# A block boundary of a two-layer kernel: unit table made amid the shared experts, two routed units loaded ahead of the boundary, last shared round reordered, two activation buffers

## The chip, the cores and the metric
The kernel runs on one core of one Trainium2 chip. TensorE (PE) multiplies, VectorE (DVE) and ScalarE (ACT) do the elementwise work, GpSimd (POOL) issues indirect DMAs, SyncE (SP) issues ordinary ones. The metric is the device time of one execution in microseconds. Three runs of the kernel before gave 1190.65, 1191.03 and 1192.99 us, so 1191.03 us is the median.

## The reference
The input has 2 x 2048 tokens of 256 numbers. All of it is float32.
```
x = x + layernorm(attention(layernorm(x)))      # gated attention unit, squared-relu scores
x = x + layernorm(ffn(layernorm(x)))
# ffn, T = 4096 tokens, 32 routed experts (inner size 128), top 6 of each token, and 2 shared experts
scores   = sigmoid(xf @ gate_weight.T)
topk_idx = top 6 of (scores + bias) within the best 4 of 8 groups
tw       = 2.5 * scores[topk_idx] / sum
routed   = sum over the chosen experts e: tw[e] * (silu(xf @ gu[e,:I].T) * (xf @ gu[e,I:].T)) @ dn[e].T
shared   = (silu(xf @ shared_gate_w.T) * (xf @ shared_up_w.T)) @ shared_down_w.T
```

## The kernel before
The program is three blocks of code, each ended by a barrier of all five engines. At such an end each engine's queue drains its engine (a DRAIN instruction) and reports, POOL's queue collects the reports and releases all.

The first block holds the attention, and at its end the two shared experts. Tokens go in 8 blocks of 512 (`NBLK`). Each matrix product in float32 is made of three passes on a high and a low part of each operand (`product`, L23 to L27), so each operand has to be split: ACT copies the high part, DVE subtracts it for the low one. For each block the router picks experts, DVE works out the row of each token and choice in a table by expert, and POOL scatters the normalised rows there, 6 scatters for each 128 tokens, 24 for a block (`scatter`, L452), about one in 1.27 us. Behind the last scatter POOL waits until all have landed (`landed`).

The shared experts run in 8 rounds, n = 0 to 7, each on one block. Round n, as PE's queue has it (L748 to L764): `shared_up(n + 1, 0)` (12 products of 512 columns, into the two banks of parity n + 1), `turn_shared(n + 2)` (8 transposes), `shared_down(n)` (24 products of 256 columns, into two banks), `shared_up(n + 1, 1)`. Between up and down lies a chain for each half h of the inner size: ACT's silu (`shared_silu`, L956), DVE's product (`shared_multiply`, L1366), ACT's high part (`split_act`, L964) and DVE's low part (`shared_split`, L1373). The pair of high and low has one buffer for each half (`act_pair`, in qT for h = 0 and kT for h = 1), so ACT's `split_act(n, h)` waits for the end of `shared_down(n - 1)` (semaphore `sh_ready`). ACT also normalises the rows of round n + 3 (`normalise_shared`, L935) and copies the result of down out of PSUM (`shared_out`, L969); the next up of that parity waits for this copy (`sh_taken`).

Behind the last round come, all within the first block, the unit table: DVE computes from the rows of each expert how the work falls into units of 384 rows of one expert (`units`, L1383 to L1411), PE turns two columns (`turn_units`, L729), and DVE casts the result to integers (L1413). Then the barrier.

The second block does the routed experts in some 80 units. SP reads each unit's expert and first row from the table into registers and issues two loads, the rows (`x_rows`, 480 KB, L1521) and the expert's weights (`w_raw`, 384 KB, L1532), into rings of 4 buffers. PE turns the rows (L1583), then runs up, and down for the unit before. ACT and DVE split rows, weights and activations. POOL scatters the results (L1554). The third block sums each token's six results, normalises and stores. The order of the work is written out by hand for each engine; waits are on semaphores.

## Time and profile before
| | |
|---|---|
| median of 3 runs | 1191.03 us |
| the profiled execution's own time | 1193.37 us |
| its span in the trace | 1191.5 us |
| mean granted PE clock in it | 0.974 of 2.4 GHz |
| PE busy | 1091.7 us, 92% |
| DVE, ACT, POOL busy | 764.0, 760.8, 552.4 us |
| first block, to the release of its barrier | 0 to 767.0 us |
| second block | 767.1 to 1109 us |
| third block | 1109 to 1191.5 us |

The span begins at the first recorded instruction; all stamps below are microseconds from there. The execution's own time is 1.9 us longer than its span. PEclk is the clock granted to TensorE: 1.00 is 2.4 GHz, 0.50 is 1.2 GHz. A row's square bracket tells how long the engine had been idle before the instruction, and what ended the wait.

### The profile page before, as it was taken

The page shows a single profiled execution, that of the slowest core. Times are in us where ns is not written, and L with a number is a line of the kernel's source. Part 1 is how long each engine was busy: PE and PEld are TensorE (multiplying, and loading weights), DVE is VectorE, ACT ScalarE, POOL GpSimd, SP SyncE. Part 2 cuts the span into 40 slices and gives each one's busy share as a digit, 9 for nine tenths or more (in the row PEclk, how much of TensorE's full clock was granted, in tenths as well). Part 3 has the DMA queues.
Part 4 walks back from the last instruction along what each step waited for, and adds up shares of the span by engine and source line. Part 5 has one row for each costly group of instructions (what it writes and reads, how often), then busy time and mean ns, then how long its engine had stood idle before and what let it go on. Part 6 is the DMA issues. An engine that isn't in the chain of part 4 may idle for free. (4 is left out here: it accounts for less than half of the span.)

```text
span 1191.5 us, 21741 instructions
## 1 busy us (share of the span) xinstructions
PE 1091.7 (92%) x5802; PEld 917.9 (77%) x5802; DVE 764.0 (64%) x2030; ACT 760.8 (64%) x1502; POOL 552.4 (46%) x660
## 2 busy tenths in 40 slices
PE   3999999998999999999999889589999999998586
PEld 3778888877887788888778777489999999998232
DVE  4962354655569743646455756268888888887397
ACT  3766646554657666475546466179999999998022
POOL 3300010453437015363624576337777777777254
PEclk9999999999999999999999999789999999999699
DMA  5457101032224494140312632289999999995797
GB/s 174 142 189 235 36 1 57 16 118 84 76 78 171 155 324 161 47 155 36 130 75 80 211 131 110 91 293 328 318 328 327 317 324 323 329 329 206 307 417 276
DMA packets 79615, 223.57 MB, mean 188 GB/s; under 512 B 13730, under 2 KB 35618, under 8 KB 76962
## 3 DMA queue, kind: packets, MB, share of 16 engines
q1 hardware_dynamic: 53042, 146.11, 36.7%
q0 software_dynamic: 20736, 62.94, 13.3%
q10 hardware_dynamic: 5776, 13.76, 3.0%
q8 instruction: 31, 0.51, 0.2%
q14 instruction: 30, 0.25, 0.1%
HBM read 143.08 MB, written 96.89 MB: 201 GB/s over the span
## 5 line engine op out<-in xcount | busy, mean ns | idle before, releaser
L1554 POOL DMA_INDIRECT y_scratch<-y_out,y_index x240 | 235.4, 981 | 110.9 <-ACT y_out L1656 61.7
L1143 DVE TENSOR_TENSOR s_pairs<-s_f,s_pairs 128x512 fp32r<-128x512 f32 x128 | 88.6, 692 | 218.4 <-ACT s_pairs L832 217.0
L25 PE MATMUL bank<-s_pairs,v_hi 128*128 128x512 f32 x512 | 206.3, 403 | 15.5 <-DVE s_pairs L1143 8.8
L452 POOL DMA_INDIRECT rows_scratch<-token_rows,row_index x168 | 172.2, 1025 | 87.2 <-issue 44.9
L27 PE MATMUL bank<-s_pairs,v_lo 128*128 128x512 f32 x512 | 202.4, 395 | 0.0
L26 PE MATMUL bank<-s_pairs,v_hi 128*128 128x512 f32 x512 | 201.3, 393 | 0.0
L826 ACT ACTIVATE s_f<-bank,last_bias 128x512 f32<-128x512 f32 x120 | 82.5, 687 | 181.0 <-PE bank L27 180.9
L25 PEld LDWEIGHTS bank<-s_pairs,v_hi 128*128 128x128 f32 x512 | 97.0, 190 | 41.5 <-issue 15.3
L25 PE MATMUL bank<-uT_hi,w_up_hi 128*128 128x384 f32 x320 | 116.3, 363 | 1.9 <-DVE w_up_lo L1696 1.2
L27 PEld LDWEIGHTS bank<-s_pairs,v_lo 128*128 128x128 f32 x512 | 96.8, 189 | 22.2
L26 PEld LDWEIGHTS bank<-s_pairs,v_hi 128*128 128x128 f32 x512 | 97.1, 190 | 19.8
L1656 ACT ACTIVATE y_out<-bank,y_weight 128x256 f32<-128x256 f32 x240 | 96.3, 472 | 20.3 <-PE bank L27 17.7
L27 PE MATMUL bank<-uT_hi,w_up_lo 128*128 128x384 f32 x320 | 108.4, 339 | 0.0
L26 PE MATMUL bank<-uT_lo,w_up_hi 128*128 128x384 f32 x320 | 108.3, 338 | 0.0
L1678 DVE TENSOR_TENSOR uT_lo<-bank,uT_hi 128x384 fp32r<-128x384 f32 x162 | 82.4, 549 | 13.7 <-ACT uT_hi L1631 13.6
L426 POOL TENSOR_SCALAR mv<-mv 128x2 f32<-128x2 f32 x16 | 3.9, 246 | 180.2 <-DVE mv L1162 179.5
L832 ACT ACTIVATE s_pairs<-s_f 128x512 fp32r<-128x512 f32 x128 | 80.9, 632 | 4.0
L829 ACT ACTIVATE s_f<-s_f 128x512 f32<-128x512 f32 x128 | 80.9, 632 | 4.1
L1780 PE MATMUL bank<-y_in,ident 128*128 128x512 f32 x128 | 60.9, 627 | 22.1 <-DMA y_in<-y_scratch 22.1
L1583 PE MATMUL bank<-ident,x_rows 128*128 128x128 f32 x486 | 67.6, 276 | 13.8 <-DMA x_rows<-rows_scratch 13.8
L1631 ACT ACTIVATE uT_hi<-bank 128x384 fp32r<-128x384 f32 x162 | 71.1, 499 | 10.8 <-PE bank L1583 10.6
L25 PE MATMUL bank<-w_down_hi,unit_pair_hi 128*128 128x256 f32 x240 | 67.6, 282 | 2.4 <-DVE unit_pair_lo L1711 2.4
(288 smaller groups left out, 2705.8 us busy)
## 6 DMA issues: line engine op xcount, KB each, us to landing
x_rows<-rows_scratch SPq DMA_DIRECT2D x81, 480.0 KB, 4.8
w_raw<-in_expert_w SPq DMA_DIRECT2D x81, 384.0 KB
y_in<-y_scratch SPq DMA_DIRECT2D x16, 1536.0 KB, 19.9
rows_scratch<-in_fill_rows SPq DMA_DIRECT2D x32, 480.0 KB, 11.7
u_scratch<-u_blk ACTq DMA_DIRECT2D x8, 1024.0 KB, 4.2
u_blk<-u_scratch SPq DMA_DIRECT2D x8, 1024.0 KB, 4.8
x_res<-in_x SPq DMA_DIRECT2D x9, 512.0 KB, 4.5
x_scratch<-x_res SPq DMA_DIRECT2D x8, 512.0 KB, 2.9
```

The lines of the kernel that those rows point to most:

```text
L25: pe.matmul(out, w[0], x[0], start=first, stop=False)
L26: pe.matmul(out, w[0], x[1], start=False, stop=False)
L27: return pe.matmul(out, w[1], x[0], start=False, stop=last)
L452: pool.indirect_dma_start(rows_dram, bass.IndirectOffsetOnAxis(ap=row_index[slot(B)][:, t, c:c + 1], axis=0), token_rows[slot(B)][:, t, :] ...
L826: act.activation(s, bank[4 + j % 2][:], ACT.Relu, bias=last_bias[:], scale=SCORE_SCALE).then_inc(Z["scores_taken"], 1)
L829: act.activation(s, s, ACT.Square).then_inc(Z["squared"], 1)
L832: act.activation(s_hi[j % 2], s, ACT.Copy).then_inc(Z["s_hi_ready"], 1)
L1143: dve.tensor_tensor(s_lo[j % 2], s_f32[:, j % 2, :], s_hi[j % 2].bitcast(F32), ALU.subtract).then_inc(Z["s_lo_ready"], 1)
L1554: pool.indirect_dma_start(y_dram, bass.IndirectOffsetOnAxis(ap=y_index[k][:, t:t + 1], axis=0), y_out[k][:, t, :], None).then_inc(M[scatte ...
L1631: act.activation(uT[k % 2][0][:, c, :], bank[4 + c][:, 0:N_UNIT], ACT.Copy).then_inc(M["x_hi"], 1)
L1656: act.activation(y_out[k][:, t, :], bank[6 + t // 2][:, t % 2 * D:(t % 2 + 1) * D], ACT.Copy, scale=y_weight[k][:, t:t + 1]).then_inc(M["y ...
L1678: dve.tensor_tensor(uT[k % 2][1][:, c, :], bank[4 + c][:, 0:N_UNIT], uT[k % 2][0][:, c, :].bitcast(F32), ALU.subtract).then_inc(M["x_lo"], 1)
```

## The change
1. **Table.** The first eight steps of the unit table (`units_before`) run on DVE at the end of round 4, the rest of the computation (`units`) at the end of round 5. `turn_units` on PE stands in round 6 behind `shared_up(7, 0)`, and the cast (`keep_units`) at the end of round 6, behind `shared_split(7, 1)`.
2. **Loads.** SP waits for the cast inside the first block, reads two units' entries, loads their weights (`first_w`, in the memory of `u_blk`), waits until all scatters have landed (`row_free`), and loads their rows (`first_rows`, in the memory of `o_w`). The routed block's rings use these buffers as their entries 0 and 1, and SP there begins with unit 2. Other tensors of that block are laid out in another order. Its first ACT and DVE work is now the split of unit 0's weights, then the split of its rows.
3. **Last round.** In round 6, PE does half of `shared_down(6)` (tiles 0 and 1) ahead of `shared_up(7, 1)` and half behind it, and ACT's `shared_out(6)` moves behind `split_act(7, 1)`.
4. **Activation buffers.** The pairs have two buffers, by the parity of n, and `split_act(n, h)` waits for `shared_down(n - 2)`.

```
@@ the first block's memory
-            act_pair = [[halves[h][s][:, 0:BLK] for s in range(2)] for h in range(2)]
+            act_pairs = [[[halves[h][s][:, at:at + BLK] for s in range(2)] for h in range(2)] for at in (0, L - BLK)]
+            first_w = over("first_w", [P, 2, DC + 1, 2 * I], F32, u_blk)
+            first_rows = [over(f"first_rows{k}", [P, UT, ROW], F32, o_w[k]) for k in range(2)]
@@ SP, end of the first block
                 sp.wait_ge(Z["filled"], 16 * (N_ROUTED + 1))
+                sp.wait_ge(Z["table_ready"], 1)
+                rows_ = []
+                for k in range(2):
+                    rows_.append(sp.value_load(unit_table[0:1, 1, k:k + 1], ...
+                    expert = sp.value_load(unit_table[0:1, 0, k:k + 1], min_val=0, max_val=N_ROUTED - 1)
+                    sp.dma_start(first_w[:, k], expert_w[bass.ds(expert, 1)].rearrange("e p c n -> p (e c) n")
+                                 ).then_inc(first_loaded[f"w_loaded{k}"], 16)
+                sp.wait_ge(Z["row_free"], TB * NBLK + AHEAD)
+                for k in range(2):
+                    sp.dma_start(first_rows[k][:], rows_dram[bass.ds(rows_[k], N_UNIT), :]
+                                 .rearrange("(p t) d -> p t d", p=P)).then_inc(first_loaded[f"rows_loaded{k}"], 16)
@@ PE, the rounds
                     turn_shared(n + 2)
-                    shared_down(n)
+                    if n == NBLK - 2:
+                        turn_units()
+                    shared_down(n, range(TB if n != NBLK - 2 else 2))
...
                     shared_up(n + 1, 1)
+                    if n == NBLK - 2:
+                        shared_down(n, range(2, TB))
...
-                turn_units()
@@ ACT
                     act.wait_ge(Z["product_ready"], 2 * n + h + 1 + AHEAD)
-                    if n > 0:
-                        act.wait_ge(Z["sh_ready"], n)
-                    act.activation(act_pair[h][0], act_f32[:, h, :], ACT.Copy).then_inc(Z["act_hi"], 1)
+                    if n > 1:
+                        act.wait_ge(Z["sh_ready"], n - 1)
+                    act.activation(act_pairs[n % 2][h][0], act_f32[:, h, :], ACT.Copy).then_inc(Z["act_hi"], 1)
...
-                    shared_out(n)
+                    if n != NBLK - 2:
+                        shared_out(n)
...
                     split_act(n + 1, 1)
+                    if n == NBLK - 2:
+                        shared_out(n)
@@ DVE
+                def keep_units():
                     dve.wait_ge(Z["units_turned"], 1)
-                    dve.tensor_copy(unit_table[0:1, :, :], turned_units[0:1, :, 0:LIST])
+                    dve.tensor_copy(unit_table[0:1, :, :], turned_units[0:1, :, 0:LIST]).then_inc(Z["table_ready"], 1)
...
+                    if n == 4:
+                        units_before()
+                    if n == 5:
+                        units()
                     if n == 6:
-                        units()
+                        keep_units()
@@ the routed block
+            w_raw = [first_w[:, 0], first_w[:, 1]] + [sb(f"w_raw{k}", [P, DC + 1, 2 * I])[:] for k in (2, 3)]
+            x_rows = [*first_rows, *[sb(f"x_rows{k}", [P, UT, ROW]) for k in (2, 3)]]
@@ SP
-                groups = more_groups(sp) + 1
-                with sp.Fori(0, groups) as m:
-                    for k in range(GROUP):
-                        load_unit(m * GROUP + k, k)
+                more = more_groups(sp)
+                with sp.Fori(0, more) as m:
+                    for k in range(2, GROUP + 2):
+                        load_unit(m * GROUP + k, k % GROUP)
+                for k in range(2, GROUP):
+                    load_unit(more * GROUP + k, k)
@@ ACT and DVE
-                take_x(0, 0, 0)
                 split_up(0, 0, 0)
                 split_down(0, 0, 0)
+                take_x(0, 0, 0)
```

PE's queue around the boundary before: the last three products of `shared_down(7)`, the table's transposes (`ident,unit_pair`), the branches of the block's end, and the first two units' transposes.
```order
L25 MATMUL bank<-uv_w_hi,kT_hi 128x256
L26 MATMUL bank<-uv_w_lo,kT_hi 128x256
L27 MATMUL bank<-uv_w_hi,kT_lo 128x256
L729 MATMUL bank<-ident,unit_pair 32x128 x2
L128 UNCONDITIONAL_BRANCH
L1574 UNCONDITIONAL_BRANCH
L1583 MATMUL bank<-ident,x_rows 128x128 x6
```
In the changed kernel the transposes stand earlier, between the last products of `shared_up(7, 0)` (`s_pairs,uv_w`) and the first of `shared_down(6)` (`uv_w,qT`), here in PE's queue of round 6:
```order
L25 MATMUL bank<-s_pairs,uv_w_hi 128x512
L26 MATMUL bank<-s_pairs,uv_w_hi 128x512
L27 MATMUL bank<-s_pairs,uv_w_lo 128x512
L748 MATMUL bank<-ident,unit_pair 32x128 x2
L25 MATMUL bank<-uv_w_hi,qT_hi 128x256
L26 MATMUL bank<-uv_w_lo,qT_hi 128x256
L27 MATMUL bank<-uv_w_hi,qT_lo 128x256
```
So nothing of the table is left behind `shared_down(7)`, and `shared_down(6)` has `turn_units` ahead of it.

SP's queue at the end of the first block before: the last loads of the residual, the branches, and the routed block's first reads of the table.
```order
L395 DMA x<-x_scratch 128x4x256
L128 UNCONDITIONAL_BRANCH
L1511 UNCONDITIONAL_BRANCH
L1508 TENSOR_LOAD more_units
L1508 ISA x2
L1536 UNCONDITIONAL_BRANCH
L1536 ISA
L1525 TENSOR_LOAD unit_table
```
And now, the part of it that is new (`first_rows_69` and `first_rows_70` are the two row buffers); the routed block's own first load behind it is that of unit 2:
```order
L415 TENSOR_LOAD unit_table
L415 ISA x2
L416 ISA
L416 DMA first_w<-in_expert_w 128x768
L420 ISA
L420 DMA first_rows_69<-rows_scratch 128x960
L420 ISA
L420 DMA first_rows_70<-rows_scratch 128x960
L131 UNCONDITIONAL_BRANCH
```
Four reads of the table and four loads moved ahead of SP's end of the block.

## Rows read from the trace of the kernel before

**Rows 1.** The stretches view: core, span, busy (instructions) of each engine, PEclk, DMA share, GB/s.
```profile
757.20:762.60 5.40, 5.35 (x24) 5.20 (x24) 3.64 (x19) 0.00 (x0) 1.15 (x1) 0.50 0.17 61
...
800.00:1100.00 300.00, 295.95 (x2036) 288.86 (x2034) 251.70 (x682) 276.46 (x682) 223.85 (x229) 1.00 0.92 314
```

**Rows 2.** Timeline of PE over the boundary: start, us, line, operation, [idle before, releaser].
```profile
757.25 0.55 PE L25 MATMUL bank<-uv_w_hi,qT_hi 128*128 128x256 f32 x1 [2.88 <-DVE kT_lo L1373]
...
762.64 0.96 PE L729 MATMUL bank<-ident,unit_pair 128*32 128x128 f32 x4
774.05 1.51 PE L1583 MATMUL bank<-ident,x_rows 128*128 128x128 f32 x6 [10.45 <-DMA x_rows<-rows_scratch]
778.95 1.51 PE L1583 MATMUL bank<-ident,x_rows 128*128 128x128 f32 x6 [3.39 <-DMA x_rows<-rows_scratch]
780.12 0.67 PE L25 MATMUL bank<-uT_hi,w_up_hi 128*128 128x384 f32 x1
...
784.00 0.82 PE L1583 MATMUL bank<-ident,x_rows 128*128 128x128 f32 x6
```

**Rows 3.** One line of the kernel, L128: the queues' ends of the attention block.
```profile
L128 POOLq EVENT_SEMAPHORE  x2: 17/17/17, 767.0 to 767.0; - x2
...
L128 POOLq DRAIN  x1: 6920/6920/6920, 760.0 to 760.0; - x1
...
L128 DVEq DRAIN  x1: 368/368/368, 763.7 to 763.7; - x1
```

**Rows 4.** One line of the kernel, L1459: the ends of the routed block.
```profile
L1459 POOLq DRAIN  x1: 2513/2513/2513, 1106.5 to 1106.5; - x1
```

**Rows 5.** One line of the kernel, L1728: the ends of the last block.
```profile
L1728 POOLq DRAIN  x1: 365/365/365, 1186.8 to 1186.8; - x1
...
L1728 ACTq DRAIN  x1: 14/14/14, 1191.3 to 1191.3; - x1
```

**Rows 6.** The page's costliest groups: form, count, busy us, mean ns, idle before, releaser.
```profile
L1583 PE MATMUL bank<-ident,x_rows 128*128 128x128 f32 x486 | 67.6, 276 | 13.8 <-DMA x_rows<-rows_scratch 13.8
```

**Rows 7.** Timeline of SP's queue: the routed block's first loads.
```profile
770.62 0.39 SPq L1521 DMA_DIRECT2D x_rows<-rows_scratch  x1
771.27 0.36 SPq L1532 DMA_DIRECT2D w_raw<-in_expert_w  x1
773.82 0.35 SPq L1521 DMA_DIRECT2D x_rows<-rows_scratch  x1
```

**Rows 8.** Timeline of ACT: shared round 4, and the routed block's start.
```profile
732.52 0.63 ACT L964 ACTIVATE qT_hi<-s_f 128x512 fp32r<-128x512 f32 x1 [2.18 <-PE bank L27]
...
767.19 0.20 ACT L1625 ACTIVATE warm<-ident 128x1 f32<-128x1 f32 x1 [3.35 <-PEq L128]
...
775.99 0.62 ACT L1635 ACTIVATE w_up_hi<-w_raw 128x512 fp32r<-128x512 f32 x1
776.51 0.41 ACT L1639 ACTIVATE w_down_hi<-w_raw 128x256 fp32r<-128x256 f32 x1
```

**Rows 9.** Timeline of PE: the gaps ahead of rounds 1 and 5.
```profile
689.24 0.47 PE L25 MATMUL bank<-xsT,uv_w_hi 128*128 128x512 f32 x1 [1.05 <-ACT shared L969]
...
695.12 0.36 PE L25 MATMUL bank<-uv_w_hi,qT_hi 128*128 128x256 f32 x1 [1.98 <-DVE kT_lo L1373]
...
736.23 0.47 PE L25 MATMUL bank<-xsT,uv_w_hi 128*128 128x512 f32 x1 [1.05 <-ACT shared L969]
```

**Rows 10.** Timeline of DVE: the table, and the first unit's split.
```profile
757.03 0.52 DVE L1383 TENSOR_TENSOR spare_table<-count,multiples 128x352 f32<-128x352 f32 x1
...
759.53 0.19 DVE L1396 TENSOR_TENSOR spare_table<-spare_table 128x32 f32<-128x32 f32 x1
...
760.51 0.15 DVE L1404 TENSOR_SCALAR unit_pair<-unit_pair 128x1 f32<-128x1 f32 x1
...
763.64 0.35 DVE L1413 CAST unit_table<-bank 1x194 int32<-1x194 f32 x1 [2.28 <-PE bank L729]
775.54 1.14 DVE L1678 TENSOR_TENSOR uT_lo<-bank,uT_hi 128x384 fp32r<-128x384 f32 x2 [11.55 <-ACT uT_hi L1631]
```

More of the change, by code:

```diff
@@ L126, in gau_moe_sandwich @@
         shared = tensor(whole, "shared", [P, NT, D])
+        first_loaded = {f"{what}_loaded{k}": sem(whole, f"first_{what}_loaded{k}") for what in ("rows", "w")
+                        for k in range(2)}
         with ExitStack() as attn:
@@ L245, in gau_moe_sandwich @@
                 rows0_loaded sh_loaded sh_hi sh_lo xs_normed xs_turned xs_hi xs_lo up_ready silu_ready
-                act_hi act_lo sh_ready table_step units_ready units_turned""".split()
+                act_hi act_lo sh_ready table_step units_ready units_turned table_ready""".split()
             ahead = """x_turned xT_hi_ready xT_lo_ready proj_taken v_lo_ready q_ready k_ready
@@ L713, in shared_up, with shared_down @@
                     last.then_inc(Z["up_ready"], 1)
-                def shared_down(n):
+                def shared_down(n, tiles_=range(TB)):
                     pe.wait_ge(Z["act_hi"], 2 * n + 2)
                     pe.wait_ge(Z["act_lo"], 2 * n + 2)
-                    for t in range(TB):
+                    for t in tiles_:
                         o = shared_bank(n, t // 2)[:, (t % 2) * D:(t % 2 + 1) * D]
                         for h in range(2):
-                            last = product(pe, o, [a[:, t * P:(t + 1) * P] for a in act_pair[h]],
+                            last = product(pe, o, [a[:, t * P:(t + 1) * P] for a in act_pairs[n % 2][h]],
                                            [w[h][:, DC, :] for w in sh_w], h == 0, h == 1)
-                    last.then_inc(Z["sh_ready"], 1)
+                    if tiles_.stop == TB:
+                        last.then_inc(Z["sh_ready"], 1)
                 def turn_units():
@@ L1466, in two_pairs @@
                 return [[sb(f"{name}_{h}{k}", shape, F32R) for h in ("hi", "lo")] for k in range(2)]
-            w_raw = [sb(f"w_raw{k}", [P, DC + 1, 2 * I]) for k in range(GROUP)]
-            x_rows = [sb(f"x_rows{k}", [P, UT, ROW]) for k in range(GROUP)]
+            Y_RING = GROUP
             w_up = two_pairs("w_up", [P, DC, 2 * I])
             w_down = two_pairs("w_down", [P, D])
-            Y_RING = GROUP
+            unit_pair = two_pairs("unit_pair", [P, N_UNIT])
+            sb("rows_hole", [P, (home[o_w[1].name] + EC * D * 4 - nc.sbuf_base) // 4])
+            uT = two_pairs("uT", [P, DC, N_UNIT])
+            y_out = [sb(f"y_out{k}", [P, UT, D]) for k in range(Y_RING)]
+            w_raw = [first_w[:, 0], first_w[:, 1]] + [sb(f"w_raw{k}", [P, DC + 1, 2 * I])[:] for k in (2, 3)]
+            x_rows = [*first_rows, *[sb(f"x_rows{k}", [P, UT, ROW]) for k in (2, 3)]]
+            unit_act = two("unit_act", [P, N_UNIT])
             meta = two("meta", [P, UT, 2])
@@ L1476, in gau_moe_sandwich @@
             y_weight = [sb(f"y_weight{k}", [P, UT]) for k in range(Y_RING)]
-            uT = two_pairs("uT", [P, DC, N_UNIT])
-            unit_act = two("unit_act", [P, N_UNIT])
-            unit_pair = two_pairs("unit_pair", [P, N_UNIT])
-            y_out = [sb(f"y_out{k}", [P, UT, D]) for k in range(Y_RING)]
             warm = sb("warm", [P, 1])
+            assert nc.sbuf_base <= home[u_blk.name] and home[o_w[0].name] >= home[unit_pair[1][1].name] + N_UNIT * 4
             ready = """x_hi x_lo up_hi silu_ready act_hi warmed""".split()
-            ready += [f"{what}_loaded{k}" for what in ("rows", "w") for k in range(GROUP)]
+            ready += [f"{what}_loaded{k}" for what in ("rows", "w") for k in (2, 3)]
             ahead = """y_free placed x_turned x_kept up_lo down_hi down_lo up_ready product_ready act_lo
```

35 lines of the change are left out of this document (21 added, 14 removed).

## The prediction
> **What bounds the kernel now.** I read the page's first two parts, then the stretches, then PE's timeline over the boundary, then what ended each queue's block, last the gaps inside the shared rounds. In the routed stage PE is busy 295.95 of 300 us, the DMA engines 0.92 of the time, at the full clock [rows 1], so there PE sets the pace, and a stage that starts earlier ends earlier by as much. The chain of waits is short here and says nothing of the boundary. PE's timeline does: the last `shared_down` starts at 757.25 after 2.88 us of waiting, the table's transposes run at 762.64, and then PE stands for 10.45 us until the first rows land, turns them at 774.05, stands 3.39 us for the second unit's rows, turns those at 778.95 and starts the first `up` at 780.12 [rows 2]. That start is my clock for the change: what it gains, the kernel gains.
>
> The 10.45 us are two pieces. The barrier is released at 767.0 [rows 3] and ACT works at 767.19 [rows 8]. SP issues the first rows 3.6 us later, at 770.62 [rows 7], and they land 3.43 us after that (774.05). What releases the barrier is not the table: DVE's queue is done at 763.7 + 0.37 = 764.05, but POOL's own drain starts at 760.0, when the last scatter has landed, and lasts 6.92 us [rows 3]. At the end of the routed block the same drain, behind the same kind of scatters, takes 2.51 us [rows 4]; at the end of the last block, behind ordinary work, 0.37 us, though ACT's queue is done 4 us later [rows 5]. Everything turns on this 6.92.
>
> **The change part by part.**
>
> *Rounds and buffers.* ACT's high part at 732.52 waited 2.18 us for `shared_down(4)` [rows 8]; behind it stood normalise (four activations) and `shared_out`, and for that PE waited 1.05 us at 736.23 [rows 9]. With two buffers the first two run during down, and the 1.05 us go. The like gap of 1.05 at 689.24 goes too, but behind it PE waits 1.98 us for DVE at 695.12 [rows 9], which nothing here makes earlier, so that one returns nothing. Rounds 1 to 3 have routing work of the last block in ACT's way, not down. Gain 1.05 us; bounds 0 and 2.1 us (both gaps).
>
> *Table.* It costs DVE 760.51 + 0.15 - 757.03 = 3.6 us up to the ready columns. The first eight steps (759.53 - 757.03 = 2.5 us [rows 10]) delay round 6's product, on which `shared_up(6, 1)` waits; between the two ups PE has down (at the full clock half of the 5.4 us that it takes at 0.50 [rows 1], 2.7 us) and 8 transposes, more than 2.5 us, so nothing. The rest up to the columns (1.13 us) now stands between DVE's low part and `turn_units`, and PE waits for it: +1.1 us, and the transposes +0.5 (half of the 0.96 of rows 2, taken at 0.50 clock [rows 1]). Below it cannot cost less than the transposes, 0.5.
>
> *Last round.* Half of `shared_down(6)` (1.4 us) moves behind `shared_up(7, 1)`, into the 2.88 us that PE waited: -1.4. Sum over these: -1.05 + 1.6 - 1.4 = -0.9, so `shared_down(7)` starts at 756.4. With only 1.5 us of idling before it, I expect it at the full clock: 2.7 us instead of 5.4. So PE is done at 759.1, ACT's last copy (taken as long as DVE's two splits of [rows 10], 1.1 us) at 760.2. At the low level again: 761.8 and 762.9. These times matter only if POOL's drain lets them.
>
> *Cast and SP's chain.* The cast follows the low part of round 7, ends at 756.4 + 0.35 = 756.7. SP reads two entries and issues weights; such a pair of reads takes 773.82 - 771.27 - 0.36 = 2.2 us [rows 7]. Weights 0 at 758.9, weights 1 at 761.4, rows 0 at 762.1 (the scatters have landed at 760.0; POOL's pace and start are as before), rows 1 at 762.7, SP done at 763.1. Rows 0 land 3.43 us behind their issue: 765.5. Bounds: 764.5 with quick reads, 767 if both weights hold them up.
>
> *Boundary.* Its release is the last of SP (763.1), ACT (760.2) and POOL's drain, whose end the trace gives only in bounds: 762.5 (760.0 + 2.51) and 766.9 (760.0 + 6.92). The 6.92 might be POOL's own work, but the drain ends 2.9 us behind DVE's queue's end, close to the 2.51 us with all others quiet. I take the reading that it stretches while the others work: then it ends 2.5 to 2.9 us after the last of them, here by 763.2, and the release is at 763.2.
>
> By the Trainium skill (Perfetto Trace Analysis, section Sequencer-only Instruction), the profile shows of a DRAIN only its execution, not its wait for semaphores. By that, the trace agrees: the drain of [rows 5] does not hold the wait for ACT; and it speaks against my reading, for the first rival. The skill's page SBUF — State Buffer (section Who interferes with whom) has DVE and GpSimd block each other on a shared port, the later one until the first is done. That would be one way for my reading; no row shows it for a drain.
>
> *First units.* Unit 0: turned at 765.5 (rows). ACT split its weights meanwhile. From turn to DVE's last low part of it took 775.54 + 1.14 - 774.05 = 2.63 us, then PE may turn unit 1, whose rows are there, and 1.17 us later (780.12 - 778.95) `up` starts: 765.5 + 2.6 + 0.1 + 1.2 = 769.4. In place of 780.12, that is 10.7 us. The moved loads leave SP free to issue unit 2 at 763.2 + 3.6 = 766.8; PE wants it behind the first `up`, which at the low clock takes 784.00 - 780.12 = 3.9 us [rows 2], at 773.3: covered, where the second load of before took 5.1 us. Unit 3, 3.2 us behind (773.82 - 770.62), is covered likewise. The clock will be low at the start as before, since PE still stands for 6 us; where it recovers may shift by 2 us, worth 1 us either way. The order of ACT's splits costs nothing where rows come last. The other layout of buffers I cost at nothing: nothing in the stage's rows depends on a place.
>
> Sum for the profiled execution: 1193.37 - 10.7 = 1182.7. The median before is 2.3 us lower than that execution; 1191.03 - 10.7 = **1180.3 us**.
>
> **The rivals.**
>
> *The drain is POOL's own, 6.9 us.* For it: its start is tied to the scatters and 0.37 us in [rows 5] shows no waiting. Against: 2.51 us at the other boundary. Then the release stays at 767.0 and what goes is SP's chain behind it. Unit 0 is turned at 767.15; but ACT now has 0.2 + 0.52 + 0.41 us of warming and weights ahead of the rows [rows 8], so they start at 768.4, DVE ends its two splits some 2 us later (a copy of ACT's, then the 1.14 us of [rows 10]), PE turns unit 1 at 770.4, `up` at 771.6: gain 8.5, 1182.5 us.
>
> *The drain is stretched by the new loads.* Four transfers (1.7 MB) are now in flight at the boundary, where none was; if the drain runs until they land (767) and then its 2.5 us, the release is at 769.5, `up` 4.5 us later as in the first rival: gain 6.1, 1184.9 us.
>
> *The change does not do what it says:* if SP's new part starts only when the engines are done anyway (a queue in front of it, or the wait for scatters much later than 760.0), all four loads land as before. The drain bounds the release then, 767, the gain is under 2 us: 1190.
>
> *Slower.* In the routed loop two of the four buffers of rows and weights lie at other places, and SP's loop begins at entry 2. DMA is at 0.92 [rows 1]; if each unit's load got longer, PE would wait for rows in each of about 79 units, where before it waits for none but the first two (13.8 us in all for `x_rows` [rows 6], which are the 10.45 and 3.39). From 10.7 / 79 = 0.14 us a unit it eats the gain; at 0.2 us the time is 1191.03 - 10.7 + 15.8 = 1196.1 us. Nothing in the profile speaks for it; against it, the transfers have the same sizes and order.
>
> **How the numbers follow.** My forecast 42%, POOL's own drain 35%, stretched by loads 12%, not what it says 4%, slower 3%; 4% for an even shorter boundary (rows 0 at 764.5, a clock that recovers early: 1178). The forecast's own range is 1178.8 to 1182. The range for 8 in 10 runs from 1178.4, the early bound, to 1185.4, past the third case. About 2.4 us, 0.2%, is what a measurement tells from no change: the first three cases and the short one are all beyond it, 93%; within 0.2% lies the fourth, 4%; slower 3%.
>
> **What would show it.** POOL's drain at the first block's end: about 3 us and a release near 763 (forecast), 6.9 and 767 (first rival), over 9 (second). The gap at 736 is gone, one of 1 to 1.5 us stands ahead of `turn_units`, `shared_down(7)` starts near 756.4 and takes 2.7 us. SP's weights go out at 759 and rows at 762, the first `up` starts at 769.4. PE's waits for rows in the routed stage, 13.8 us before, should be nearly only the first. It would be wrong altogether if PE waited for rows in later units, or if its busy time in 300 us of the stage fell below 295.

## The result and the profile after

The changed kernel takes 1186.12 us (median of 13 runs, 1184.06 to 1189.14), the kernel before on the same chips 1193.45 us (13 runs, 1190.65 to 1195.85). The ratio is 0.994, with a 95% interval of 0.993 to 0.9951: it is faster by 7.3 us, 0.6%, with bounds of 5.8 and 8.4 us. I forecast 1180.3 us and a gain of 10.7 us; the range for 8 in 10 runs ended at 1185.4 us, 0.7 us below the measured time. The three runs shown at first had a median of 1191.03, 2.4 us below that of the thirteen. The profiled execution after took 1188.21 us with a span of 1186.4.

PE's timeline over the boundary (start, us, line, operation, [idle before, releaser]), to be read beside [rows 2]:

```profile
748.94 0.62 PE L748 MATMUL bank<-ident,unit_pair 128*32 128x128 f32 x4 [1.10 <-DVE unit_pair L1436]
...
756.82 0.36 PE L25 MATMUL bank<-uv_w_hi,qT_hi 128*128 128x256 f32 x1 [1.48 <-DVE kT_lo L1398]
...
768.07 1.51 PE L1628 MATMUL bank<-ident,first_rows 128*128 128x128 f32 x6 [8.19 <-PEq L131]
770.95 1.51 PE L1628 MATMUL bank<-ident,first_rows 128*128 128x128 f32 x6 [1.37 <-DVE uT_lo L1723]
772.12 0.67 PE L25 MATMUL bank<-uT_hi,w_up_hi 128*128 128x384 f32 x1
...
775.01 0.82 PE L1628 MATMUL bank<-ident,x_rows 128*128 128x128 f32 x6
```

The wait ahead of the table's transposes is 1.10 us, the last `shared_down` starts at 756.82 behind 1.48 us of waiting, the first unit's rows are turned at 768.07, and the first `up` starts at 772.12 where it started at 780.12. The stretches (core, span, busy and instructions of each engine, PEclk, DMA share, GB/s), beside [rows 1]:

```profile
757.20:762.60 5.40, 2.68 (x23) 2.48 (x22) 0.00 (x0) 1.09 (x2) 1.28 (x2) 1.00 0.61 205
764.00:774.00 10.00, 4.56 (x19) 4.22 (x20) 3.48 (x8) 3.51 (x8) 0.00 (x0) 0.52 0.29 101
```

PE now has `shared_down` at the full clock. It runs from 756.82 to 757.20 + 2.68 = 759.88, 3.1 us, where it took 5.5 us before (757.25 to 762.72). Who ends the attention block, beside [rows 3] (line L131 now; start in us behind the length in ns):

```profile
L131 POOLq EVENT_SEMAPHORE  x2: 17/17/17, 767.6 to 767.7; - x2
L131 DVEq DRAIN  x1: 984/984/984, 756.0 to 756.0; - x1
...
L131 ACTq DRAIN  x1: 1112/1112/1112, 759.9 to 759.9; - x1
L131 POOLq DRAIN  x1: 6920/6920/6920, 760.6 to 760.6; - x1
L131 SPq DRAIN  x1: 122/122/122, 761.8 to 761.8; - x1
```

DVE's queue is done at 757.0, ACT's at 761.0, SP's at 761.9, and the block ends at 767.6, with POOL's drain, which takes 6920 ns as before, to the nanosecond. SP's loads are out long before that:

```profile
758.62 2.12 SPq L416 DMA_DIRECT2D first_w<-in_expert_w  x2
760.93 0.85 SPq L420 DMA_DIRECT2D first_rows<-rows_scratch  x2
```

The weights go out from 758.62, the rows from 760.93 to 761.78, yet nobody uses them before 767.6. So PE waits for the boundary ("<-PEq L131"), and in the timeline above no longer for a load: of the 13.8 us for rows [rows 6] nothing is left. The gap of 1.05 us at 736 [rows 9] is gone. The routed block ends as before with POOL's drain, beside [rows 4]:

```profile
L1497 POOLq EVENT_SEMAPHORE  x2: 17/17/17, 1104.0 to 1104.1; - x2
...
L1497 POOLq DRAIN  x1: 2513/2513/2513, 1101.4 to 1101.4; - x1
```

### The profile page after: what moved, and what is told of

Same layout as the page of the kernel before. It is cut to its first block and busy times, and to the rows that moved or that the text cites. A ratio compares the mean times of both kernels' runs of the same rounds, so it can differ in the third digit from the quotient of the medians.

```text
span 1186.4 us, 21724 instructions
## 1 busy us (share of the span) xinstructions
PE 1088.7 (92%) x5802; PEld 916.2 (77%) x5802; DVE 763.4 (64%) x2030; ACT 761.5 (64%) x1502; POOL 552.7 (47%) x660
## 5 line engine op out<-in xcount | busy, mean ns | idle before, releaser
L1599 POOL DMA_INDIRECT y_scratch<-y_out,y_index x240 | 237.9, 991 | 103.0 <-ACT y_out L1701 53.8
L1701 ACT ACTIVATE y_out<-bank,y_weight 128x256 f32<-128x256 f32 x240 | 96.2, 472 | 20.4 <-PE bank L27 17.4
L25 PEld LDWEIGHTS bank<-uT_hi,w_up_hi 128*128 128x128 f32 x320 | 60.4, 189 | 12.0 <-issue 9.4
```

Of the source, the lines that this page charges most:

```text
L25: pe.matmul(out, w[0], x[0], start=first, stop=False)
L1599: pool.indirect_dma_start(y_dram, bass.IndirectOffsetOnAxis(ap=y_index[k][:, t:t + 1], axis=0), y_out[k][:, t, :], None).then_inc(M[scatte ...
L1701: act.activation(y_out[k][:, t, :], bank[6 + t // 2][:, t % 2 * D:(t % 2 + 1) * D], ACT.Copy, scale=y_weight[k][:, t:t + 1]).then_inc(M["y ...
```

## The experiments

One measure serves for all of them: how long after the end of POOL's last scatter in the attention block the first `up` starts. It leaves out that in single executions the whole attention block ends up to 5 us earlier or later (POOL's last scatter ends between 754.95 and 760.17 in the profiles of this study), which moves POOL, PE and DVE together. It is itself a reading of one execution. "Before" and "two buffers alone" differ by 1.4 us in it and not in their medians; this lies wholly in how long the second unit's rows took behind the first's (first unit's transposes to second unit's: 4.90 and 3.41 us). So it is good to some 1.5 us where PE waits for the second unit's rows, as in those two kernels. The medians come from separate comparisons, in which the kernel before took 1193.16 to 1194.11 us; each ratio below is to the kernel before in the same comparison.

| kernel | last scatter ends | first up | between | median us |
|---|---|---|---|---|
| before | 758.38 | 780.12 | 21.74 | 1193.45 |
| two buffers alone | 759.56 | 779.89 | 20.33 | 1193.34 |
| loads put behind | 756.06 | 775.73 | 19.67 | 1192.36 |
| changed | 758.79 | 772.12 | 13.33 | 1186.12 |
| changed, last round as before | 759.15 | 772.35 | 13.20 | 1185.32 |
| before, SP waits for scatters | 758.35 | 778.28 | 19.93 | 1190.41 |
| changed, SP waits for scatters | 756.78 | 768.31 | 11.53 | 1182.95 |
| the same again | 754.95 | 766.46 | 11.51 | 1182.15 |
| the same, one more drain | 759.10 | 769.97 | 10.87 | 1182.73 |
| the same, five more drains | 756.82 | 767.29 | 10.47 | 1182.77 |

**Loads put behind the boundary.** One part undone:

```diff
 # attention block, SP
-sp.wait_ge(Z["table_ready"], 1)
-... (reads of the table, loads of first_w and first_rows)
 # routed block, SP, ahead of its loop
+for k in range(2):
+    row, expert = value_load(...), value_load(...)
+    sp.dma_start(first_rows[k][:], rows_dram[bass.ds(row, N_UNIT), :] ...)
+    sp.dma_start(first_w[:, k], expert_w[bass.ds(expert, 1)] ...)
```

> The changed kernel, with one part undone: SP issues the loads of units 0 and 1 (rows, then weights, each behind its two reads) at the start of the routed block instead of ahead of it. Table, rounds, buffers and their places, and SP's loop from unit 2 on stay. Theory 1 (the loads ahead are the whole of the boundary's gain): POOL's drain 6.92 us and release near 767.5 as before; rows 0 are issued 3.6 us later and land near 774.6, rows 1 near 779, the first up starts at 779.5 to 780.5 in place of 772.1, and the time is 1193 to 1194.5 us. Theory 2 (the other places of the buffers or the turned loop slow every routed unit): besides, the stretch from the third unit's transposes to the last unit's stays near the changed kernel's 311.3 us and not near the 307.3 us of the kernel before, and the time is 1196 to 1198 us. Theory 3 (the 4 us between those two are one execution's chance): the stretch lies at 307 to 310 us.

Measured: 1192.36 us (10 runs), ratio to before 0.9991 (0.9978 to 1.0004). With the loads behind, nearly nothing of the gain is left, though the table is early, the rounds are in the new order and the two buffers are there. The early table is needed all the same: SP waits for its cast before it can load a unit. PE's timeline of this kernel:

```profile
770.86 1.51 PE L1625 MATMUL bank<-ident,first_rows 128*128 128x128 f32 x6 [13.70 <-DMA first_rows<-rows_scratch]
774.57 1.51 PE L1625 MATMUL bank<-ident,first_rows 128*128 128x128 f32 x6 [2.19 <-DVE uT_lo L1720]
775.73 0.67 PE L25 MATMUL bank<-uT_hi,w_up_hi 128*128 128x384 f32 x1
```

PE waits 13.70 us, again for the rows, which land 6.2 us behind the boundary's end (764.7). So the loads ahead carry 19.67 - 13.33 = 6.3 us, and by the medians 1192.36 - 1186.12 = 6.2 us. Theory 1 has the cause right and the time 0.6 us too high: the first `up` comes 11.0 us behind the boundary's end, I had written 12 to 13. SP issues the first rows 2.5 us behind it (767.18), not 3.6 as in [rows 7]. POOL's drain is as long without loads in flight, so they do not stretch it:

```profile
L131 POOLq DRAIN  x1: 6920/6920/6920, 757.7 to 757.7; - x1
```

Theory 2 falls on the time, and the stretch from the third unit's transposes to the last unit's is 310.1 us, between the two; more on it below.

**Two buffers alone**, on the kernel before:

```diff
-act_pair = [[halves[h][s][:, 0:BLK] for s in range(2)] for h in range(2)]
+act_pairs = [[[halves[h][s][:, at:at + BLK] ...] ...] for at in (0, L - BLK)]
-if n > 0:
-    act.wait_ge(Z["sh_ready"], n)
+if n > 1:
+    act.wait_ge(Z["sh_ready"], n - 1)
```

> The kernel before, with one part of the change alone: two activation buffers in the shared rounds. Theory 1 (the gap goes and nothing takes its place): PE's gap of 1.05 us ahead of round 5 (at 736.2) is gone, the last shared down starts 1 us earlier (756.2), but the boundary's release stays with POOL's drain, which starts at 760.0 as before, so the time is that of the kernel before, 1193.5, within 0.3 us. Theory 2 (the release follows PE): the time falls by 1 us to 1192.4.

Measured: 1193.34 us (10 runs), ratio 1.0 (0.9983 to 1.0017). PE has no gap of over 1 us between 725 and 745 any more, and the median has not moved, but its interval is 2 us wide either way and cannot tell theory 1 from the 1 us of theory 2. The trace can: the last `shared_down` starts 2.4 us ahead of the end of POOL's last scatter (757.17) in place of 1.1, and the boundary's end stays with POOL's drain, which takes 6920 ns again and ends 8.5 us behind the last scatter (at 768.1), as before. That is theory 1.

**The last shared round as before**, on the changed kernel:

```diff
-shared_down(n, range(TB if n != NBLK - 2 else 2))
+shared_down(n)
 shared_up(n + 1, 1)
-if n == NBLK - 2:
-    shared_down(n, range(2, TB))
 # and ACT's shared_out(n) ahead of its shared_silu(n + 1, 1) in every round
```

> The changed kernel with the reordering of the last shared round undone: shared down of round 6 stands whole ahead of the second up of round 7, and ACT takes its output ahead of the silu. Table, buffers and loads ahead stay. Theory 1 (what PE, ACT, DVE and SP save ahead of the boundary lies beside POOL's drain): the last shared down starts 1 to 1.5 us later than the changed kernel's (seen from POOL's last scatter), the release stays 8.73 us behind POOL's last scatter, and the time is 1186.1 us within 0.7. Theory 2 (the last round's end sets the release or SP's loads): the time rises by 1 us or more, to 1187.2 or above.

Measured: 1185.32 us (4 runs), ratio to before 0.993 (0.9912 to 0.9947). PE waits 2.89 us again ahead of the last `shared_down`, where the changed kernel waits 1.48, so the reordering does save PE the 1.4 us:

```profile
758.47 0.36 PE L25 MATMUL bank<-uv_w_hi,qT_hi 128*128 128x256 f32 x1 [2.89 <-DVE kT_lo L1393]
...
772.35 0.67 PE L25 MATMUL bank<-uT_hi,w_up_hi 128*128 128x384 f32 x1
```

But the first `up` does not come later: 13.20 us behind the last scatter instead of 13.33. Even SP, whose drain starts at 763.4 here, 1.6 us later, is done long before POOL (767.8). What is saved ahead of the boundary lies beside POOL's drain: theory 1. The median is 0.8 us below the changed kernel's, where I had allowed 0.7; the interval of the ratio is 4 us wide, so it says nothing against this.

**SP waits for the last scatters in POOL's place**, at the ends of both blocks, on the changed kernel:

```diff
 # POOL, attention block
-if stop == TB * CHOICES:
+if stop == TB * CHOICES and B < NBLK - 1:
     landed(B, TB - 1)
 # SP, ahead of the rows
-sp.wait_ge(Z["row_free"], TB * NBLK + AHEAD)
+sp.wait_ge(Z["row_free"], TB * NBLK - 1 + AHEAD)
+sp.wait_ge(Z["scattered1"], 16 * CHOICES * (TB // 2) * NBLK)
 # routed block: from POOL's end to SP's
 for k in range(GROUP):
-    pool.wait_ge(M[scattered[k]], 16 * UT * (more + 1))
+    sp.wait_ge(M[scattered[k]], 16 * UT * (more + 1))
+    settled(sp)
```

> The changed kernel, but POOL no longer waits for its last scatters to land, at the end of the attention block and at the end of the routed block; SP waits for the same semaphores in its place, so POOL's drain can start when its last scatter has been issued. Theory 1 (the drain is POOL's own work of fixed length): the drains stay 6.92 and 2.51 us and start 1.8 us earlier (758.8) and 1.7 us earlier; release at 765.7, first up near 770.3, and the time falls by 3 to 3.5 us to about 1182.8. Theory 2 (the drain has to wait for scatters in flight, or its end is tied to the last scatter): the drains get longer by what they start earlier, 8.7 and 4.2 us, both releases stay, and the time is 1186 us.

Measured: 1182.95 us (4 runs), ratio to before 0.9906 (0.9881 to 0.9931). POOL's last scatter, and the block's end:

```profile
755.82 0.96 POOL L471 DMA_INDIRECT rows_scratch<-last_rows,row_index  x1 [0.30 <-issue]
```

```profile
L131 POOLq EVENT_SEMAPHORE  x2: 17/17/17, 763.8 to 763.8; - x2
L131 POOLq DRAIN  x1: 11493/11493/11493, 752.2 to 752.2; - x1
```

The drain's row is longer than I wrote for either theory, 11493 ns, since POOL's queue came to it at 752.2 with scatters still to be worked off; the last of them ends at 755.82 + 0.96 = 756.78, and the drain at 752.2 + 11.49 = 763.7. That is 6.9 us behind the last scatter, where it was 8.7: the 1.8 us for which POOL waited for the landing are gone, and the 6.9 us are not. The first `up` comes 11.53 us behind the last scatter, not 13.33. At the routed block's end the drain's end moves from 4.2 to 2.7 us behind the last scatter:

```profile
L1498 POOLq DRAIN  x1: 6169/6169/6169, 1092.2 to 1092.2; - x1
```

The last scatter ends at 1095.68 and the drain at 1092.2 + 6.17 = 1098.4. Together 1.8 + 1.5 = 3.3 us, and the medians give 3.2: theory 1. These four runs (to 1183.65) lie below all of the changed kernel's (from 1184.06); of six later ones, reported below, two do not. By the Trainium skill (Perfetto Trace Analysis, section DMA Instruction — SWDGE (GPSIMD)), such a row of POOL's ends when the descriptors are written, not when the data has moved; the trace agrees: in the changed kernel the last scatter's row ends at 758.79 and the wait for its landing at 760.6, and this is the wait that the edit takes out of POOL's queue.

**The same on the kernel before.**

> The kernel before, with that alone: SP waits for the last scatters of the attention block and of the routed block in place of POOL. Theory 1 (POOL's drain is its own work and sets both releases, with or without the change): its end moves from 8.7 to 6.9 us behind the last scatter at the first boundary, to about 765.3 where DVE's end at 764.05 does not yet hold it, and from 4.2 to 2.7 us at the second; the time falls by 3 us, to about 1190.2. Theory 2 (the gain that the changed kernel showed from this edit needs its loads ahead, since here SP's own chain of reads and loads stands behind the release or DVE's table holds it): the first boundary gives nothing, the time falls by 1.5 us at most, to 1191.7.

Measured: 1190.41 us (10 runs), ratio 0.9964 (0.9951 to 0.9977), 3.0 us below 1193.45 and 3.7 below the 1194.1 of its own comparison. The interval of the ratio is a gain of 2.7 to 5.9 us, so the 1.5 us of theory 2 are excluded. The ends of its attention block:

```profile
L128 POOLq EVENT_SEMAPHORE  x2: 17/17/17, 765.3 to 765.4; - x2
L128 POOLq DRAIN  x1: 11772/11772/11772, 753.5 to 753.5; - x1
...
L128 ACTq DRAIN  x1: 1112/1112/1112, 762.7 to 762.7; - x1
L128 DVEq DRAIN  x1: 370/370/370, 763.6 to 763.6; - x1
```

The block ends at 765.3, with POOL again (DVE is done at 764.0): theory 1. In this form, too, the change is worth 7.5 us (1190.41 - 1182.95) to 8.3 us (1190.41 - 1182.15) by the medians, and 6.1 to 6.9 us by the ratios. That is as much as without it, within the noise.

**What the drain is.** Four kernels look at it. Drains were added ahead of the last 24 scatters, behind the 12th of them, and in the routed block:

```diff
 scatter(NBLK - 2, 8, ALL)
-scatter(NBLK - 1, 0, ALL)
+pool.drain()
+scatter(NBLK - 1, 0, 12)
+pool.drain()
+scatter(NBLK - 1, 12, ALL)
 # routed block, behind the scatters of units 0 and 1
+pool.drain()
```

> The changed kernel with three drains of POOL's added: ahead of the last block's 24 scatters, after the 12th of them, and in the routed block behind the scatters of units 0 and 1. Its time means little; the lengths of the drains are what is looked at. Theory 1 (the length depends on what POOL ran since its last drain; ordinary operations and 168 scatters in the attention block, scatters alone in the routed one): the first drain takes about 6.9 us, the second and the one at the block's end, behind 12 scatters each, about 2.5 us. Theory 2 (the length grows with the scatters still known to the queue): the one behind 6 scatters in the routed block takes well under 2.5 us, and those of the attention block grow from one to the next. Theory 3 (it belongs to the block's end, for example to code that is fetched there): the added ones take under 1 us, those at the ends stay 6.92 and 2.51.

The first took 4965 ns. The second, and the one at the block's end:

```profile
L522 POOLq DRAIN  x1: 6614/6614/6614, 737.9 to 737.9; - x1
```

```profile
L131 POOLq DRAIN  x1: 1024/1024/1024, 762.9 to 762.9; - x1
```

The second starts with scatters still in the queue and ends 2.1 us behind the last of them (742.49); the one at the end takes 1.02 us instead of 6.92; the one behind 6 scatters in the routed block ends 3.4 us behind the last of them, and the one at that block's end takes 2020 ns. So an added drain takes work away from the one at the end, against theory 3, but the lengths fit neither 1 nor 2: 6 scatters cost more than 12. Its one run took 1186.42 us.

Then a small fill behind the last scatter, on the kernel in which SP waits:

```diff
 scatter(NBLK - 1, 0, ALL)
+pool.memset(norm_tmp[:, 0, :], 0.0)
```

> The same kernel (SP waits in POOL's place, 1182.95 us), with one small fill of a 128x4 tile by POOL behind the last of the attention block's scatters, ahead of the drain. Theory 1 (the wait belongs to whatever POOL runs next behind scatters, the drain is only the first to show it): the fill starts or ends some 4 to 7 us behind the last scatter, and the drain behind it is under 1 us; release unchanged within 0.3 us. Theory 2 (only a drain waits for it): the fill takes 0.2 to 0.3 us at its place, and the drain ends 6.9 us behind the last scatter or 6.9 us behind the fill.

```profile
756.80 0.12 POOL L522 MEMSET norm_tmp<- 128x4 f32 x1
```

```profile
L131 POOLq EVENT_SEMAPHORE  x2: 17/17/17, 763.9 to 764.0; - x2
L131 POOLq DRAIN  x1: 11577/11577/11577, 752.3 to 752.3; - x1
```

The fill runs at once, in 0.12 us, directly behind the last scatter, and the drain ends at 752.3 + 11.58 = 763.9, 6.9 us behind the fill: theory 2. Ordinary work of POOL's does not wait for whatever the drain waits for. Its one run took 1183.93 us.

Then drains where POOL idles anyway, first five (ahead of the first `post_rstd` of the blocks of tokens, the last at 660), then only that last one, 54 scatters ahead of the end:

```diff
+pool.drain()
 post_rstd(B, 0)
```

> The changed kernel with SP waiting for the last scatters in POOL's place at both blocks' ends (1182.95 us), and with further drains of POOL's in the attention block, where POOL idles 8 us and more ahead of the first statistics of a block of tokens (L444), the last of them near 675; behind that one 54 scatters follow. The drain at the block's end took until 6.91 us behind the last scatter without them. Theory 1 (the drain works off something that scatters and ordinary operations leave since the last drain): each added drain but the first is short, for 24 scatters about a seventh of 6.9 us or some 1 us, the one at the end takes 2 to 3 us behind the last scatter, the release comes 4 us earlier if SP and ACT (their own ends near 762) let it, that is at 762 to 763, and the time is 1179.5 to 1180.5 us. Theory 2 (a drain behind ordinary operations and scatters has a fixed price of 5 to 7 us, whatever their number): each added drain takes 5 to 7 us in POOL's idle time, the last stays 6.9 us behind the last scatter, and the time is 1183 us, or later where an added drain outlasts POOL's idle time.

> The changed kernel with SP waiting in POOL's place (1182.95 us), and one further drain of POOL's alone, in its idle time near 660 to 675, ahead of the last 54 scatters. With five added drains the last one took 4.48 us behind the last scatter instead of 6.91. Theory 1 (its length depends on what came since the drain before it): 4.48 us again, the release 2.4 us earlier, rows of unit 0 then hold the first up (1.0 us earlier), the time is 1182 us. Theory 2 (it depends on the number of all drains or scatters before): another length, between 4.5 and 6.9 us, and the time is 1182 to 1183 us.

Measured: 1182.77 us (4 runs) with five, ratio to before 0.9919 (0.9897 to 0.9942), and 1182.73 us (6 runs) with one, ratio 0.991 (0.9888 to 0.9931). With one:

```profile
L131 POOLq EVENT_SEMAPHORE  x2: 17/17/17, 763.6 to 763.7; - x2
L131 POOLq DRAIN  x1: 8994/8994/8994, 754.6 to 754.6; - x1
```

```profile
765.92 1.51 PE L1631 MATMUL bank<-ident,first_rows 128*128 128x128 f32 x6 [5.78 <-DMA first_rows<-rows_scratch]
...
769.97 0.67 PE L25 MATMUL bank<-uT_hi,w_up_hi 128*128 128x384 f32 x1
```

With five added drains neither theory came true: the last drain ended 4.48 us behind the last scatter, not 2 to 3 and not 6.9, and the time is 1182.77 us, not near 1180. With one it ends at 754.6 + 8.99 = 763.6, 4.49 us behind the last scatter (759.10), as with five. So what came since the drain before decides its length and not the number of drains, theory 1 of the one added drain. But a count of scatters does not give it: the five added ones ended 2.3, 6.7, 5.1, 2.5 and 6.0 us behind their last scatters, with 18, 48, 24, 24 and 24 scatters since the drain before. The rule stays open.

What matters here is another thing: the release is 2.4 us earlier, and the rows of unit 0 hold PE now ("<-DMA first_rows"), so that only 0.7 and 1.1 us of it reach the first `up`; the medians cannot tell these kernels from the one without the added drains.

**The pace of the routed stage.** In the profiles of before and after, the gain was 9.0 us at the third unit's transposes (784.00 and 775.01), but 5.0 us at the block's end. Two questions: is that the new layout, and what is the pace? From the first of the 240 scatters of the routed block to the last (their starts), the profiled executions took 314.75, 317.53 and 316.19 us with the places of before (before, two buffers alone, SP waiting), and 318.72, 317.56, 315.97, 317.52 and 316.44 us with the new ones (after, loads behind, last round as before, and SP waiting twice). The two profiles that I compared are the shortest and the longest of these. The means are 316.2 and 317.2 us; a difference of 1 us between the layouts can't be told from chance, one of 4 us is not there. (The kernels with added drains or the fill took 316.2 to 318.1 us.)

To see what bounds the stage, one of the three products of each routed `down` was left out (its output is then not the full product):

```diff
-last = product(pe, bank[6 + b][...], [unit_pair slices], [w_down pair])
+pe.matmul(o, w[0], w_down[k % 2][0][:], start=True, stop=False)
+last = pe.matmul(o, w[0], w_down[k % 2][1][:], start=False, stop=True)
```

> The changed kernel with one of the three products left out of every routed down (the low part of the activations times the high part of the weights), which takes PE about 0.28 x 3 = 0.8 us less a unit and leaves all other engines' work as it is. Theory 1 (PE sets the pace of the routed stage, as the forecast took it): the stretch from the third unit's transposes to the last unit's falls from 311 us towards 78 x 3.1 = 245 us, or to what ACT with 0.93 of the time busy allows, 290 us, and POOL's scatters follow. Theory 2 (POOL's scatters, 0.96 us and 0.30 us between two, are as tight a bound): the 240 scatters still take 240 x 1.27 to 1.33 = 305 to 318 us from the first to the last, the end of the routed block moves by less than 14 us, and POOL has no waits for y_out from the first tens of units on instead of from unit 40.

Two stretches of the changed kernel, and then the same of this one:

```profile
800.00:925.00 125.00, 123.54 (x843) 119.74 (x843) 103.35 (x281) 114.57 (x282) 90.26 (x94) 1.00 0.94 322
950.00:1075.00 125.00, 123.61 (x856) 121.12 (x855) 104.74 (x286) 115.21 (x285) 96.23 (x95) 1.00 0.94 323
```

```profile
800.00:925.00 125.00, 118.50 (x768) 111.17 (x766) 105.34 (x287) 118.26 (x288) 93.20 (x96) 1.00 0.95 327
950.00:1075.00 125.00, 119.80 (x777) 112.58 (x776) 107.08 (x291) 119.09 (x291) 95.40 (x97) 1.00 0.95 329
```

PE has 856 matmuls in the second stretch of the changed kernel and 777 here, nearly a tenth less for as many units (95 and 97 scatters), and yet its row says 123.6 and 119.8 busy us: the busy time falls far less than the work. The stretch from the first scatter to the last falls only from 318.7 to 311.2 us, that from the third unit's transposes to the last unit's from 311.3 to 303.4 us, not towards 245 or 290; the one run took 1181.32 us. That is theory 2. In the second stretch of the changed kernel POOL has 96.2 us of scatters and 0.30 us ahead of each of 95, together 124.7 of 125 us. From unit 40 on it never waits for an output, in either kernel, and the last 120 scatters take 156.9 and 153.3 us. In the first 40 units it does wait, 0.4 to 1.8 us in every eight units here, where I had it waiting no more; there ACT (118.3 of 125 us busy here) stands as near to its limit, and which of the two holds the stage there I can't say. The kernel of three added drains says something of these 40 units: its drain in the routed block set POOL back, POOL waited for no output from there on, and its 240 scatters took 317.8 us, as in the others.

One rival is left. The DMA engines are busy 0.94 to 0.95 of these stretches, and POOL's rows may be long because the transfers behind them are slow: at their shortest, a scatter every 1.26 us, the 240 would take 302 us and not 311 to 319. The run with a product left out points the same way: 3.6 of its 7.5 us lie in the last 120 scatters, where POOL waits for nothing in either kernel, since fewer of its scatters are slow. So POOL's rows are not a fixed price, and no run here separates POOL's own work from the DMA engines.

The faster kernel once more:

> The changed kernel with SP waiting for the last scatters in POOL's place, once more, for the time of its faster form over more runs and for another look at the routed stage. If the first runs hold: 1182.9 us within 0.7; drains until 6.91 and 2.7 us behind the last scatters; and if the differences between the routed stages of single executions are chance, the 240 scatters take between 315 and 319 us from the first to the last.

Measured: 1182.15 us (6 runs, 1179.85 to 1186.91), ratio to before 0.9913 (0.9888 to 0.9939), its first scatter to its last 316.44 us, its first `up` 11.51 us behind POOL's last scatter. Its drains end 6.9 and 2.7 us behind the last scatters, as expected. The boundary is repeated to 0.02 us, but two of the six runs (1184.57 and 1186.91) lie among the changed kernel's. All ten runs of this form have a median of 1182.95 us, 3.2 us below the changed kernel's, and the rows of the two boundaries carry that it is faster, more than the runs by themselves.

## Why the forecast missed

*Direction and place: right.* The gain sits where I put it, at the first `up`, and it comes from the loads ahead: 6.3 us of it go with them.

*The rounds, the table, the last round: right, and worth what the boundary lets them be.* The wait of 1.1 us ahead of `turn_units` is there (1.10), the last `shared_down` starts at 756.82 (756.4 forecast), at the full clock and in 3.1 us (2.7), the cast ends near 757, the weights go out at 758.6 (758.9) and the rows at 760.9 (762.1). ACT is done at 761.0 (760.2). I had written that these times matter only if POOL's drain lets them, and it does not: neither undoing the last round nor the two buffers alone moved the boundary's end as seen from the last scatter.

*The boundary: wrong, the step that failed.* The step is the one that sized POOL's drain. I read the 6.92 us of POOL's drain [rows 3] as stretched by the work of the others, since it ended 2.9 us behind DVE and a drain elsewhere took 2.51 us [rows 4]. DVE's queue now ends 7.1 us earlier and the drain is 6920 ns still. It is POOL's own, as the first rival had it, to which I gave 35%: the release is at 767.6 and not at 763.2. Nor is it stretched by the new loads, the second rival: with the loads behind it is 6920 ns too. The first rival's times came out nearly: seen from POOL's last scatter (758.38 in the profile of before), it had the first `up` at 771.6 - 758.38 = 13.2 us, measured 13.33; the forecast had 11.0. A row at hand spoke against my reading: the last block's drain took 0.37 us though ACT worked on for 4 us [rows 5], so other engines' work did not stretch that one, which followed ordinary work and no scatters. What spoke for my reading was that the drain's end lay near the end of DVE's queue plus 2.5 us, and that was a coincidence. Why the same drain takes 6.92 us at this boundary and 2.51 at the next stays open. The statement of the Trainium skill that I set against my reading (Perfetto Trace Analysis, section Sequencer-only Instruction), that the row shows execution and not the wait for semaphores, was the better guide: the trace agrees, as the row stayed at 6920 ns when DVE's queue ended 7.1 us earlier. The runs add that the row holds the engine's own backlog (11.49 us with scatters in the queue).

*Behind the boundary: right in sum, in part by luck.* With the drain shortened, the first `up` came 10.5 and 10.9 us behind the last scatter, with rows as its last wait; the forecast, which had the drain out of the way, said 11.0. But two terms of it were off and nearly made up for each other. SP issued the first rows 2.2 us behind the last scatter (761.26 with one added drain) and not 3.7, since its reads and loads followed each other faster than I had taken from [rows 7]; and PE could turn them 4.7 us behind their issue (765.92), with five added drains 4.3 us, and not 3.43. The failed step itself was worth 13.33 - 11.0 = 2.3 us of the gain.

*"In the routed stage PE sets the pace": wrong as a reason.* The busy share of PE [rows 1] does not show it. POOL's scatters are as tight, and with a tenth of PE's matmuls gone the stage was only 7.5 us shorter than in the changed kernel's profile, 6.0 us shorter than the mean. The conclusion drawn from it, that a stage that starts earlier ends earlier by as much, held within what chance does to single executions (some 4 us between the shortest and the longest), since POOL starts earlier as well, its first scatter at 780.04 in place of 789.02. The places of the buffers cost nothing that shows. But my sign for "wrong altogether", less than 295 us of PE in 300, would have been no sign at all.

*The number.* Of the 5.8 us between 1180.3 and 1186.12, 2.4 are the base: I took off from a median of three runs, and thirteen gave 1193.45. 2.3 are the drain. The remaining 1.1 us stay open: the profiled execution before had its first `up` 13.1 us behind the boundary's end, two others with the same order of loads 13.0 and 11.8 us, so a part of what I counted as gain may be one execution's slow second load; and the interval of the ratio is 2.6 us wide. I wrote that the profiled execution lay 2.3 us above the median and went by the median; the profiled execution was the typical one.

## What to carry to other kernels

- At a block's end, ask what each queue still has to work off after its last instruction, and not only which engine is busy last. A drain behind scatters of POOL's took 1 to 7 us here, its start is what can be moved, and a wait for a landing belongs on a queue that has nothing to drain.
- What is saved ahead of a boundary is worth nothing while another queue ends it; find that queue first, then sum.
- A busy share of 0.99 does not name the bound of a pipelined stage: see whether another engine's instructions follow each other without a wait. And a base of three runs, 0.2% off here, can cost as much as a mechanism.

## What the runs showed of the hardware that I had not expected

- POOL's drain at the attention block's end takes 6920 ns in every profile in which POOL is idle when it starts and no other drain was added, and ends 6.9 us behind the last scatter where it isn't. An ordinary fill passes at once (0.12 us). With another drain 54 scatters ahead it is 4.49 and 4.48 us in two kernels, with one 12 scatters ahead 1.02 us: repeatable, but not in proportion to the scatters.
- From the 120th scatter of the routed block on, 4 to 9 of 24 scatters take over 1.0 us and up to 1.4 instead of 0.96, and POOL waits for no output from there on; ahead of it, where POOL waits once a unit, 0 to 3 in 24 do. With a product left out it is 2 to 6 of 24. With a drain added in the routed block, POOL waits for nothing behind it, and 5 to 8 of 24 are slow from the start. So the slow ones come where POOL is behind, and not at a place in the block. Why is not known.
- PE's clock after the boundary recovers at different places. In the changed kernel it was granted 0.73 of the time from the first `up` (772.12) to the third unit's transposes (775.01), which is between its levels of 1.2 and 2.4 GHz; in the kernel where SP waits 0.52, so nearly all at the lower one, and the stretch is 3.9 us long instead of 2.9:

```profile
772.12:775.01 2.89, 2.89 (x14) 2.86 (x13) 1.88 (x4) 1.30 (x3) 0.00 (x0) 0.73 0.85 300
```

```profile
768.31:772.17 3.86, 3.86 (x15) 3.83 (x14) 1.87 (x4) 1.32 (x3) 0.00 (x0) 0.52 0.88 264
```

In both, PE had stood for the boundary (8.19 and 6.42 us) and then worked on the first two units' transposes. In the other profiles the same stretch is 2.9 to 4.0 us long, and in all five others with a shorter drain or SP waiting on the changed kernel 3.6 to 4.0. The start that is 1.8 us earlier loses 1 us again here. I had allowed for such a shift with 1 us either way.
